# Toeplitz tiles of a convolution loaded as four blocks of 32 rows without their zeros, the first pass stored after its convolutions, and the projection weights loaded one stage ahead

## The diff under test

Each tile of `toep` is loaded with four DMAs, for rows 0 to 31, 32 to 63, 64 to 95 and 96 to 125, and each leaves out the columns that are zero in all its rows, so that it moves 158, 190, 222 or 252 of the 252 elements of each row and channel. What isn't loaded has to be zero: GpSimd clears one half of all tiles at the start, and the other half of the six ring tiles whenever the kind of Toeplitz matrix changes between two stages (`kinds`); SyncE waits for that on `near_zero`. The loop over the two passes is written out on SyncE and GpSimd. Both parts of pass 1 are stored after its last product; the stores of pass 2 stay where they were. `w_proj` of pass 1 is loaded in `first_norm`, that of pass 2 in the middle of the convolutions of pass 1 (and once more, unused, in those of pass 2).

```diff
-def first_norm(nc, k, d, ident, bn, fm, h0_dram):
+def first_norm(nc, k, d, ident, bn, fm, w_proj, h0_dram):
...
         @block.sync
         def _(sp):
+            sp.dma_start(w_proj[:, :, :], d["w_proj"][:, 0, :, :]).then_inc(w_in, 16)
             with sp.Fori(0, NQ // U) as i:
...
+            sp.wait_ge(w_in, 16)
...
-def convolutions(nc, k, d, fm, filt_dram, att_dram):
+def convolutions(nc, k, d, fm, w_proj, filt_dram, att_dram):
...
-        w_proj = k.sb(ctx, "w_proj", [F, 2, 2 * WIDE])
...
+        BLOCK = 32
+        LOADS = -(-HALF // BLOCK)
+        kinds = ((0, 1), (1, 0), (0, 1))
...
+        def zeroed(m):
+
+            n = 0
+            for s in range(1, STAGES):
+                n += min(max(m - s * 2 * NW + 1, 0), TR)
+            return n
+
         @block.sync
         def _(sp):
-            with sp.Fori(0, PASSES) as g:
-                sp.wait_ge(proj_copied, g * BANKS + 4)
-                sp.dma_start(w_proj[:, :, :], d["w_proj"][:, bass.ds(g, 1), :, :].rearrange("f g o n -> f (g o) n")).then_inc(w_in, 16)
+            for g in range(PASSES):
                 for m in range(TILES):
                     s, c = m // (2 * NW), (m % (2 * NW)) * 2
-
-                    kind, first = ((0, 1), (1, 0), (0, 1))[s]
-                    at = filt_dram.ap().rearrange("r s c t -> (r s c t)")[
-                        bass.ds(g * (WIDE * PAD) + ((kind * STAGES + s) * F + c) * PAD + first, 1)]
-                    src = bass.AP(at.tensor, at.offset, [[1, HALF], [PAD, 2], [1, L]])
+                    kind, first = kinds[s]
+                    base = g * (WIDE * PAD) + ((kind * STAGES + s) * F + c) * PAD + first
+                    if m == TILES // 2:
+                        sp.wait_ge(proj_copied, g * BANKS + BANKS + 4)
+                        sp.dma_start(w_proj[:, :, :], d["w_proj"][:, 1, :, :]).then_inc(w_in, 16)
                     sp.wait_ge(conv_done, g * TILES + m + 1)
-                    sp.dma_start(toep[:, m % TR, :, :], src).then_inc(toep_in[m % TR], 16)
+                    sp.wait_ge(near_zero, g * (2 * TR) + 1 + zeroed(m))
+                    for a in range(0, HALF, BLOCK):
+                        rows = min(BLOCK, HALF - a)
+                        lo, hi = (0, L - a) if kind else (max(0, HALF - a - rows), L)
+                        at = filt_dram.ap().rearrange("r s c t -> (r s c t)")[bass.ds(base + a + lo, 1)]
+                        src = bass.AP(at.tensor, at.offset, [[1, rows], [PAD, 2], [1, hi - lo]])
+                        sp.dma_start(toep[a:a + rows, m % TR, :, lo:hi], src).then_inc(toep_in[m % TR], 16)
+                sp.wait_ge(w_in, g * 16 + 32)
...
-                        pe.wait_ge(toep_in[r % TR], g * (16 * TILES // TR) + 16 * (r // TR) + 16)
+                        pe.wait_ge(toep_in[r % TR], g * (16 * LOADS * TILES // TR) + 16 * LOADS * (r // TR + 1))
...
             act.sem_inc(proj_copied, 4)
+            act.sem_inc(w_in, 16)
...
             pool.sem_inc(att_stored, 1)
-            with pool.Fori(0, PASSES) as g:
+            pool.memset(toep[:, :, :, 0:HALF], 0.0).then_inc(near_zero, 1)
+            for g in range(PASSES):
...
+                for s in range(1, STAGES):
+                    for m in range(s * 2 * NW, s * 2 * NW + TR):
+                        pool.wait_ge(conv_done, g * TILES + m + 1)
+                        near = slice(HALF, L) if kinds[s][0] else slice(0, HALF)
+                        pool.memset(toep[:, m % TR, :, near], 0.0).then_inc(near_zero, 1)
                 for v in range(STORES):
-                    pool.wait_ge(prod_done, g * STEPS + STEPS - (STORES - 1 - v) * (CG // QC) + 4)
+                    pool.wait_ge(prod_done, g * STEPS + STEPS - (STORES - 1 - v) * (CG // QC if g == PASSES - 1 else 0) + 4)
```

More of the change, by code:

```diff
@@ L280, in first_norm @@
         hn_ready = k.sem("hn_ready")
+        w_in = k.sem("w_in_b")
         h_done = k.sem("h_done")
@@ L409, in convolutions @@
         zeros_set = k.sem("zeros_set")
+        near_zero = k.sem("near_zero")
         rev_ready = k.sem("rev_ready")
@@ L1898, in audio_tower @@
             fm = k.sb(front, "fm", [F, TOK])
+            w_proj = k.sb(front, "w_proj", [F, 2, 2 * WIDE])
             tdnn(nc, k, d, ident, small, bn, fm, filt_dram)
-            first_norm(nc, k, d, ident, bn, fm, h0_dram)
-            convolutions(nc, k, d, fm, filt_dram, att_dram)
+            first_norm(nc, k, d, ident, bn, fm, w_proj, h0_dram)
+            convolutions(nc, k, d, fm, w_proj, filt_dram, att_dram)
         k.clear_sems()
```

## What the kernel has to compute

```python
h = h + _L0_attn_ref(_layernorm(h, axis=-1), L0_attn_W_proj, L0_attn_W_filt)

def _L0_attn_ref(X, W_proj, W_filt):
    B, T, W = X.shape                                # 64, 252, 128
    x = jnp.einsum('btw,wvs->btvs', X, W_proj)       # s: 4 projections
    f = jnp.einsum('tw,wvs->tvs', pe, W_filt)        # one filter per channel and stage
    ...                                              # zeros appended: causal
    y = x[..., 0]
    for i in range(STAGES):                          # 3
        y = irfft(rfft(y) * Ff[None, :, :, i]) * x[..., i + 1]
    return y[:, :T]
```

## Baseline

| | |
|---|---|
| time, median of 3 | 1871.25 us |
| the profiled execution's own time | 1870.11 us |
| its span | 1868.4 us |
| TensorE matmul busy | 1579.8 us (85%) |
| VectorE / ScalarE / GpSimd busy | 963.8 / 768.9 / 723.6 us |
| loads of `toep` | 192 DMAs of 248.1 KB |
| stores of `att_dram` | 4 DMAs of 2016.0 KB, 11.0 us to landing |
| convolutions of pass 1 | from 203.4 us to about 313 us of the span |
| convolutions of pass 2 | from about 370 us to 479 us |

### Its profile

The page is one execution under the profiler, slowest core; times in us unless marked ns, Lnnn a source line. Parts: engine busy times, 40 slices in busy tenths (PEclk is TensorE's granted clock), DMA queues, the critical chain, the costliest instruction groups (busy, mean ns, idle before and its releaser), DMA issues. The chain is left out here.

```text
span 1868.4 us, 43373 instructions
## 1 busy us (share of the span) xinstructions
PE 1579.8 (85%) x13426; PEld 1257.8 (67%) x13427; DVE 963.8 (52%) x2980; ACT 768.9 (41%) x1490; POOL 723.6 (39%) x1082
## 2 busy tenths in 40 slices
PE   8669998998466499999999799898989860899999
PEld 5459987987365267777777465555555540799998
DVE  4780232033388625545555577877777762233333
ACT  7666202600265143333331366565656540344443
POOL 0452200500253577666664224545444463111111
PEclk9669999999665599999999899999999985899999
DMA  6321598099686221111110001111111114233333
GB/s 174 102 95 37 143 242 234 5 242 248 201 247 202 81 57 52 48 44 46 46 46 7 5 20 35 35 35 33 36 30 39 28 44 152 90 102 101 101 104 94
DMA packets 178240, 172.04 MB, mean 92 GB/s; under 512 B 34373, under 2 KB 164277, under 8 KB 176594
## 3 DMA queue, kind: packets, MB, share of 16 engines
q1 hardware_dynamic: 162562, 137.02, 26.0%
q0 software_dynamic: 15552, 33.33, 5.8%
HBM read 117.34 MB, written 52.93 MB: 91 GB/s over the span
## 5 line engine op out<-in xcount | busy, mean ns | idle before, releaser
L895 POOL DMA_INDIRECT xs_f<-xn_dram,rows x240 | 228.9, 954 | 113.5 <-issue 67.3
L1838 ACT ACTIVATE hid_i<-p_ui,b1e 128x256 f32<-128x256 f32 x280 | 117.6, 471 | 205.9 <-PE p_ui L1791 204.3
L1521 DVE TENSOR_TENSOR probs_g<-p_sc,decay 126x504 f32<-126x504 f32 x256 | 161.7, 673 | 61.5 <-PE p_sc L1288 60.2
L476 PE MATMUL p_c<-x_buf,toep 126*126 126x128 f32 x768 | 159.4, 290 | 24.1 <-DMA toep<-filt_dram 20.4
L529 DVE TENSOR_TENSOR x_buf<-p_c,x_buf 126x512 f32<-126x512 f32 x64 | 44.3, 692 | 213.8 <-PE p_c L477 213.8
L477 PE MATMUL p_c<-x_buf,toep 126*126 126x128 f32 x768 | 148.8, 276 | 0.0
L1472 POOL DMA_INDIRECT xs_dram<-xs,idx x128 | 129.2, 1009 | 49.2 <-issue 47.1
L492 ACT ACTIVATE x_buf<-p_p 126x512 f32<-126x512 f32 x128 | 79.1, 618 | 151.5 <-PE p_p L455 151.5
L476 PEld LDWEIGHTS p_c<-x_buf,toep 126*126 126x126 f32 x768 | 116.3, 191 | 36.1 <-issue 17.6
L1020 ACT ACTIVATE hid<-p,b 128x512 f32<-128x512 f32 x128 | 88.0, 687 | 127.0 <-PE p L951 126.0
L1802 PE MATMUL p_yi<-w,hid_i 128*128 x1120 | 138.5, 277 | 0.7 <-issue 0.3
(11 more groups left out here) (234 smaller groups left out, 3134.7 us busy)
## 6 DMA issues: line engine op xcount, KB each, us to landing
toep<-filt_dram SPq DMA_DIRECT2D x192, 248.1 KB
xs_i<-xs_dram SPq DMA_DIRECT2D x70, 128.0 KB, 2.0
h_i<-h_dram SPq DMA_DIRECT2D x70, 128.0 KB, 2.0
out<-res SPq DMA_DIRECT2D x70, 128.0 KB, 1.7
h_dram<-ht SPq DMA_DIRECT2D x32, 252.0 KB
att_dram<-x_buf POOLq DMA_DIRECT2D x4, 2016.0 KB, 11.0
h<-h_dram SPq DMA_DIRECT2D x16, 504.0 KB
att<-att_dram SPq DMA_DIRECT2D x64, 126.0 KB
```

What stands on the lines that cost most here:

```text
L476: pe.matmul(to, near, x[:, o, :, p, ch * B:(ch + 1) * B], start=True, stop=False)
L895: pool.indirect_dma_start(xs[:, c % 2, b, :], None, xn_dram[:, :], bass.IndirectOffsetOnAxis(ap=rows[:, p, b * EP + c:b * EP + c + 1], axi ...
L1521: m = dve.tensor_tensor(probs[:, n % 2, heads, :].rearrange("t (r p) x -> t r (p x)", p=2), p_s[0:HALF, 2 * g:2 * g + 2, 0:2 * HALF], deca ...
L1838: m = act.activation(hid[:, u, c, :], p_u[u][c // 2][:, c % 2 * RB:(c % 2 + 1) * RB], ACT.Relu, bias=b1e[:, u, c:c + 1])
```

## Expected

SyncE's issue queue was to bound the convolutions: twice +27 us, less 10 us for store and weights, is +44 us; 10 us more for the clock gave 1924 us, range 1860 to 1985.

## Timing with the edit

The edit cost 7.8% of the run time.

The changed kernel takes 2016.88 us (median of four runs, 2014.96 to 2020.45) against 1870.64 us before: a ratio of 1.0784, with an interval from 1.0747 to 1.0821. The forecast of 1924 us had the direction, but only 53 of the 146 us, and the time lies above its range.

The account below looks back on a forecast made before the run.

Parts of the forecast that it names:

- the four issues per tile on SyncE's queue: Convolution loads: a tile costs four issues in place of one, so passes take 136 us in place of 109.
- the price of an issue: SyncE's queue in the convolutions: 0.32 us plus 0.04 between issues, about 1.45 us per tile with the waits.
- The strongest way to the other side: Convolution loads: a 32-row issue holds the queue 0.2 us or less; time about 1825 us; chance of faster 0.22.
- The room for a gain: Convolutions: TensorE needs 85 us of each 109 us pass; the other 24 us, waits for tiles, could go.
- The 10 us for the later store and the earlier weights: Removing waits of 5.1 us during the first pass's store and 2.1 us for weights gains about 10 us.
- The 10 us more for TensorE's clock: Convolutions: TensorE busy only 0.6 of the time, granted clock 0.85 where it idled, costing an estimated 10 us more.

## Looking back

### Why the prediction was right in direction and far too small

- **Main cause: as forecast, the four issues per tile on SyncE's queue.** They made the kernel 146 us slower (2016.88 us against 1870.64). The changed kernel issued 335 blocks in 160 us and its queue waited 0.7 us of them for a free tile, with the DMA engines at a share of 0.49 where they had been at 0.90 (203.4 to 290 us before). With one load per tile and all else of the change kept, the kernel took 1864.56 us in place of 2016.88; with the same four loads shared by two queues it took 1858.84 us.
- **The step that failed: the price of an issue.** The forecast took 0.32 us plus 0.04 between two, 1.45 us for a tile. Measured were 0.427 us (median) and 0.478 us from start to start, 1.91 us for a tile. The first block of a tile, which comes behind the waits for semaphores, is issued in 0.33 us, as forecast, but the three right behind it take 0.43, 0.43 and 0.44 us (from 221.38 us of the changed kernel's trace), and from tile to tile it is 1.84 us; a few issues that take over 1.1 us, five in the 160 us, bring the mean to 1.91. What makes an issue right behind another longer, and what those five are, stays open. For the 90 tiles of a pass that aren't loaded ahead this is 90 x (1.91 - 1.45) = 41 us too little, 83 us in two passes, most of the 93 us by which the forecast of 1924 us missed; the passes took some 6 us more than that, and 4 us came before and between them. The 0.32 us came from the loads of the kernel before, which were 1.05 us apart, and the 0.3 us from DMAs of one row. The right rows were in the same trace. Where SyncE issues loads of matrices back to back (the timeline of its queue, start and length in us), they take 0.42 us and start 0.47 us apart:

```profile
646.37 0.42 SPq L924 DMA_DIRECT2D wk<-in_wk  x1
646.84 0.43 SPq L924 DMA_DIRECT2D wv<-in_wv  x1
647.31 0.43 SPq L924 DMA_DIRECT2D wg_r<-in_wg  x1
```

  Four times 0.47 is 1.88 us, and 90 x 1.88 + 5 = 174 us is close to the measured passes of 176.3 and 179.6 us.
- **The strongest way to the other side, that an issue of 32 rows takes 0.2 us or less and the loads follow their bytes, didn't happen.** No issue of a block in the changed kernel took less than 0.302 us. With the zeros read as before but still in four blocks, the kernel took 2016.3 us. Bytes count once the issues are few: two blocks of 70 and 56 rows, which leave out 12%, took 1856.29 us, 8 us less than one load per tile with all the bytes.
- **The room for a gain was read too large.** The forecast took the 24 us by which a pass exceeds 85 us as waits for tiles. TensorE was idle for 12.3 us of the first pass before (203.4 to 313 us); the rest lies in matmuls that start more than 0.11 us apart. The best pass of any run, with two loads per tile, took 94.8 us from first to last start.
- **The 10 us for the later store and the earlier weights were too many.** With one load per tile they were worth 5 us (ratio 0.9972, 0.9951 to 0.9994). The wait of 2.1 us for the weights at the start of the second pass's projections gave way to one of 4.7 us there, and of 3.0 us in the changed kernel, whose cause stays open.
- **The 10 us more for TensorE's clock had no ground.** The mean granted clock was 0.93 in the convolutions (210 to 370 us), in place of 1.00, the upper of its two levels, before (203.4 to 290 us). But of the 55.6 us in which TensorE was not busy it waited 51.0 us for tiles, so a slower matmul was not what set the pace. No run prices the clock by itself. In the sum these 10 us and the 10 us of gain cancelled, which was luck.
- The Trainium skill, "DMA: Bandwidth & Descriptors", section "Issuing engines are not separate DMA queues", says that starting DMAs from several engines at once saves only the sequencer's time to initiate them, which is "usually small relative to the DMA itself". The first half agrees with these runs: a second queue brought an issue every 0.254 us in place of 0.478 for the same DMAs. For a single DMA the second half agrees too: a block took 2.0 us (median) from issue to landing, its issue 0.427 us. But the DMAs of several blocks overlap and the issues of one queue do not: the four of a tile took 1.91 us, more than the 1.13 us that a whole tile took before, and sharing them between two queues was worth 158 us.

### What to carry to other kernels

Before a load is cut into pieces, multiply the pieces by the start-to-start time of issues that stand back to back on that queue, and compare the product with the step that the load feeds; issues with a pause before them look cheaper (0.32 us here) than those without (0.43). A queue that hardly ever waits for a free buffer, beside DMA engines that are half idle, is the sign of an issue limit; fewer and larger DMAs or a second, idle queue remove it (both did here), and fewer bytes do not.

### What the runs showed of the hardware

- An issue on SyncE's queue took 0.309 us (median) where one load of 248.1 KB was issued per tile and 0.427 us where four of 36.6 to 63.0 KB stood back to back; loads of 64.0 KB matrices back to back took 0.42 to 0.43 us in the kernel before. Among these loads a pause before the issue shows in its price, and the bytes do not. The price isn't the same for every DMA: in the kernel before, those of one row took 0.25 us, 0.3 us apart, and the loads of `att` (126.0 KB, four behind one another) 0.82 us, and no run tries why:

```profile
L637 SPq DMA_DIRECT2D att<-att_dram x64: 816/817/1047, 491.2 to 596.1; - x64
```

- Two queues issue side by side: 0.51 us per issue on each against 0.478 on one alone, so that the rate rose by a factor of 1.9.
- The DMA engines had no trouble with blocks of 36.6 to 63.0 KB: from two queues they moved 206 GB/s at a share of 0.79.
